# GpSimd's order in the first experts' pass: all gathers, then ten scatters, then the weight folding, and row fetches moved to queues 8 to 13

**Trace summary.** One profiled execution on the slowest core, in us unless ns is written; L12 is line 12 of the kernel. 1 busy time (PEld: TensorE's weight loads), 2 busy tenths in 40 slices (PEclk: granted clock), 3 DMA queues, 4 the chain that ended last, 5 costly groups with the idle time before them and its releaser, 6 DMA issues. The chain is left out here.

```text
span 950.4 us, 26099 instructions
## 1 busy us (share of the span) xinstructions
PE 844.9 (89%) x10838; PEld 745.0 (78%) x10838; DVE 549.0 (58%) x1688; ACT 384.9 (40%) x798; POOL 482.4 (51%) x585
## 2 busy tenths in 40 slices
PE   8579959999958789999999889997887899999996
PEld 6469959999947566677768766775665799999996
DVE  6845635555536683658386754474554366666662
ACT  5334423444304333266336633562353344444441
POOL 2779999255640002284218822883345444435667
PEclk9689998999979699999999999999988899999999
DMA  9943874444123020011101120011112644435544
GB/s 314 149 126 83 270 239 134 129 127 128 60 62 83 2 50 20 5 23 41 29 4 33 32 86 26 20 42 56 35 40 73 220 128 146 128 121 112 119 82 41
DMA packets 75458, 85.96 MB, mean 90 GB/s; under 512 B 9751, under 2 KB 62147, under 8 KB 74316
## 3 DMA queue, kind: packets, MB, share of 16 engines
q1 hardware_dynamic: 61132, 63.74, 22.9%
q0 software_dynamic: 14208, 20.55, 9.5%
HBM read 46.70 MB, written 34.01 MB: 85 GB/s over the span
## 5 line engine op out<-in xcount | busy, mean ns | idle before, releaser
L998 DVE TENSOR_TENSOR e_hid<-e_sg,e_pu 128x320 f32<-128x320 f32 x256 | 124.8, 488 | 173.9 <-ACT e_sg L939 152.5
L939 ACT ACTIVATE e_sg<-e_pg 128x320 f32<-128x320 f32 x256 | 112.0, 438 | 211.2 <-PE e_pg L896 210.9
L282 POOL DMA_INDIRECT queue<-wide_rows,slot x64 | 66.5, 1039 | 68.0 <-DVE slot L478 16.7
L894 PE MATMUL e_pg<-e_xlo,e_whi 128*128 128x320 f32 x256 | 97.1, 379 | 0.8 <-DVE e_xlo L961 0.8
L882 PE MATMUL e_po<-e_expert,e_hid 128*128 128x128 f32 x640 | 84.6, 276 | 1.3 <-DVE e_hid L998 1.3
L882 PE MATMUL e_po<-expert,e_hid 128*128 128x128 f32 x640 | 84.3, 274 | 0.0
L882 PEld LDWEIGHTS e_po<-e_expert,e_hid 128*128 128x128 f32 x640 | 80.7, 193 | 1.8 <-DVE e_hid L998 1.8
L882 PEld LDWEIGHTS e_po<-expert,e_hid 128*128 128x128 f32 x640 | 80.3, 191 | 0.1
L895 PE MATMUL e_pg<-e_xhi,e_wlo 128*128 128x320 f32 x256 | 80.1, 313 | 0.0
L896 PE MATMUL e_pu<-e_xhi,e_whi 128*128 128x320 f32 x256 | 79.8, 312 | 0.0
L896 PE MATMUL e_pg<-e_xhi,e_whi 128*128 128x320 f32 x256 | 79.8, 312 | 0.0
(11 more groups left out here) (352 smaller groups left out, 2118.7 us busy)
## 6 DMA issues: line engine op xcount, KB each, us to landing
expert<-wexp_in SPq DMA_DIRECT2D x14, 512.0 KB, 4.1
e_expert<-wexp_in SPq DMA_DIRECT2D x14, 512.0 KB, 4.2
line<-blank SPq DMA_DIRECT2D x3, 1310.0 KB, 6.5
e_xs<-queue SPq DMA_DIRECT2D x12, 327.5 KB, 4.8
e_xs<-line SPq DMA_DIRECT2D x6, 647.5 KB, 6.4
expert<-wexp_in SPq DMA_DIRECT2D x14, 256.0 KB, 2.8
e_expert<-wexp_in SPq DMA_DIRECT2D x14, 256.0 KB, 3.4
queue<-blank SPq DMA_DIRECT2D x2, 1310.0 KB, 10.0
```

The lines of the kernel that those rows point to most:

```text
L282: pool.indirect_dma_start(io.queue, bass.IndirectOffsetOnAxis(ap=k.slot[:, j, 1:2], axis=0), k.xn[:, j, :], None, bounds_check=SLOTS - 1, ...
L894: pe.matmul(out, whi[par][:, i, fs], xlo[par][:, cols], start=True, stop=False)
L939: act.activation(sg[n % 2][:], pg[n % 2][:, 0:HALF], ACT.Silu).then_inc(silued, 1)
L998: dve.tensor_tensor(hid[q % 2][:, f, c * HALF:c * HALF + HALF], sg[n % 2][:], pu[n % 2][:, 0:HALF], ALU.mult).then_inc(hidden, 1)
```

**Timings so far.**

| what | value |
|---|---|
| median of 3 timed runs | 951.91 us (948.93 to 954.05) |
| profiled execution: its time, and its span in the trace | 952.21 us, 950.4 us |
| TensorE busy, mean granted clock | 89%, 0.95 |
| GpSimd busy | 51% |
| GpSimd's first gather of queue 3, last gather of queue 7 | start 69.88 us, 135.30 us |
| spacing of gathers with nothing between them | 1.25 us |
| gathers: from issue to landing, longest between 100 and 150 us | 7.5 us |
| end of the folding on GpSimd | 169.3 us |
| granted TensorE clock, 132 to 145 us and 140 to 152 us | 0.73, 0.65 |
| first VectorE instruction of the attention | 277.90 us |

**Computes.**

```python
for k in range(TOP_K):                       # 2 choices
    eid, ew = top_k_idx[:, k], top_k_probs[:, k]
    pos = position of the token in its expert's list; valid = pos < capacity   # 8 experts x 640
    disp = zeros(E, capacity, D).at[eid, pos].add(where(valid, x, 0))
    gate = silu(einsum('ecd,efd->ecf', disp, wi_gate))      # D = 128, F = 512
    up   = einsum('ecd,efd->ecf', disp, wi_up)
    expert_out = einsum('ecf,edf->ecd', gate * up, wo)
    out += where(valid, ew * expert_out[eid, pos], 0)
x = x + 0.5 * ffn(layernorm(x))
x = x + attention(layernorm(x))
x = x + 0.5 * ffn(layernorm(x))
```

**Modification.** GpSimd issues the gathers of queues 0 to 7 one queue after the other (queue 0's last two tiles and up to queue 7, each from queue 4 on behind the transposes that free its buffer), then the ten remaining scatters in one run, and then the whole folding. The fetches of rows are given out as 3, 3, 3, 3, 3, 1, 0, 0 behind queues 8 to 15, where it was 2, 2, 2, 2, 2, 2, 4, 0. Their number stays 16.

```diff
-        SENT_WITH = (0, 0, 0, 0, 2, 2, 3, 3)
+        FETCHED_WITH = (3, 3, 3, 3, 3, 1, 0, 0)
...
             if raw:
-                folding = raw.folding(pool, k, folded)
-                for q in range(3):
+                for q in range(E):
                     pick(q)
-                sent = EARLY
-                for q in range(3, E):
-                    rows_read(pool, q - NX)
-                    for n in range(CT):
-                        pick_rows(pool, io.table, k, q, rows_of(q), n, n + 1, picked[q % NX])
-                        next(folding)
-                    for _ in range(SENT_WITH[q]):
-                        send(sent, sent + 1)
-                        sent += 1
-                        next(folding)
-                assert sent == NT
-                for _ in folding:
+                send(EARLY, NT)
+                for _ in raw.folding(pool, k, folded):
                     pass
                 pool.wait_ge(queued, 16 * NT)
                 all_stored(pool, 0)
                 pool.wait_ge(blanked, 16 * 2)
                 for q in range(E, NQ):
                     keep_tiles(CT * q, CT * q + CT)
-                    if q < LAST:
-                        fetch(2 * (q - E), 2 * (q - E) + (2 if q < LAST - 1 else 4))
+                    fetch(sum(FETCHED_WITH[:q - E]), sum(FETCHED_WITH[:q - E + 1]))
                 pool.wait_ge(k.fetched, 16 * 2 * GRP)
```

**Estimate beforehand.** TensorE was taken as busy without gaps in the first experts' pass except where rows come late. The sum was 951.9 - 12.5 (stall and lower clock) - 4.6 (end of pass) = 934.8 us; predicted 935, range 930 to 941 us.

**Effect.** The kernel now needs 1.4% less time.

The kernel now takes 937.84 us (median of 10 runs, 934.61 to 942.35) where the one before takes 951.92 (10 runs beside it): 14.1 us less, ratio 0.9858 with a 95% interval of 0.9833 to 0.9883. The profiled execution took 939.81 us, with a span of 937.7 us and a mean granted clock of 0.949.

What follows compares the result with a forecast made beforehand.

Steps and rivals of the forecast that it cites:

- The main cause: First experts' pass: TensorE waits 9.71 us on table gathers, the last issued at 135.30 us, rows due at about 132.9.
- The size of the stall and the lower clock behind it: First experts' pass: 9.9 us for the late rows plus 2.6 us for the lower clock, 12.5 us removed.
- The folding stays hidden: GpSimd, first pass: folding ends near 170 us as before, ahead of the first delivery due about 174 us.
- The feared case: Folding finishes so late that deliveries fill four row buffers and TensorE stalls: about 957 us; slower by over 0.5%: 0.02.
- The end of the pass: Four row fetches ahead of the last five deliveries; without late fetches, 4.6 us less before attention can start.
- A third fetch: GpSimd: a third row fetch per expert costs 1.28 us, fitting in 1.54 us idle before the next expert's delivery.
- that attention and the second pass would shift as a whole: After the first pass: attention and second pass unchanged, so the 12.5 and 4.6 us would reach the end in full.
- the 17.1 us forecast: Whole kernel: 12.5 us from the stall and its lower clock plus 4.6 us from the end of the pass.

**Why the prediction was right, and which step was off.**

**The main cause: queue 7's rows were gathered too late.** GpSimd issued the first experts' gathers in turn with scatters and pieces of folding, so the last gather went out at 135.3 us, although TensorE needed the rows at about 133. It stood idle for 9.71 us. With gathers first the last one goes out at 100.4 us, the transposes start at 133.4 us with no wait, and VectorE ends the pass 12.0 us earlier. The new order alone took 943.07 us against 952.32 (ratio 0.9907) and started the attention 12.1 us earlier.

**The size of the stall and the lower clock behind it: right.** I had put 9.9 + 2.6 = 12.5 us on them. Measured are 12.0, or 12.4 if one allows for the start of the pass, which lay 0.4 us later in this execution (queue 3's transposes at 84.73 us for 84.37). After the idle time the granted clock had averaged 0.65 between 140 and 152 us, a mix of its levels of 1.2 and 2.4 GHz; from 132 to 176 us it is now 1.00 (2.4 GHz), as the stage view of the changed kernel shows (PE, PEld, DVE, ACT and POOL busy, granted clock, DMA share, GB/s):

```profile
132.00:145.00 13.00, 13.00 (x101) 12.92 (x100) 7.73 (x20) 5.64 (x13) 13.00 (x31) 1.00 0.69 234
145.00:176.00 31.00, 31.00 (x242) 30.91 (x241) 19.07 (x47) 13.33 (x31) 25.56 (x39) 1.00 0.57 176
```

**The folding stays hidden: right.** It was to end near 170 us with the first delivery due at 174. It ends at 169.8 us, and the first delivery comes at 174.64 us after 4.84 us of idle time on GpSimd. The feared case, deliveries so late that the row buffers fill, did not come near.

**What I had not named: contention.** I put the late rows down to the late issue alone. Beside the gathers SyncE clears an array in DRAM in four writes of 1.3 MB, one of them issued at 132.6 us. With these clears moved behind later queues, and nothing else changed, the wait at queue 7 fell from 9.71 to 6.23 us, because the last gather's way to landing fell from 7.5 to 4.0 us. The sum was not hurt, since the early gathers escape both: none of them takes longer than 3.9 us in the changed kernel. The Trainium skill, DMA: Bandwidth & Descriptors, section "Queues, rings and completion order", says that each DMA engine takes turns between the queues that have work for it, a packet at a time; by that rule a gather beside a large write lands later, and the two runs agree (7.5 us beside the clear, 4.0 without it).

**The end of the pass: right mechanism, 0.5 us too large.** Four row fetches stood ahead of the last five deliveries. I had put 4.6 us on moving them; the stretch from VectorE's last copy to the attention shrank by 4.1 us (8.7 to 4.6). A third fetch did fit ahead of the next queue's first delivery: GpSimd's idle time there went from 1.54 to 0.31 us. The missing 0.5 us is that the last delivery starts 1.8 us after VectorE's last copy and not 1.3 as I had put it: the last copies come 0.9 us apart and the deliveries 1.28, so they still queue up. The new spread alone started the attention 3.7 us earlier and took 949.04 us against 952.32.

**The step that failed: that attention and the second pass would shift as a whole.** Attention starts 16.1 us earlier, but the median gained 14.1 and the profiled execution 12.7. The program from there to the end is the same, and it took this long in three profiled executions (stage view, from the start of attention to the end; same columns), first of the kernel before, then of the changed one, then with the new order alone:

```profile
277.90:950.40 672.50, 606.36 (x9064) 517.11 (x9064) 394.96 (x1150) 279.21 (x557) 294.21 (x354) 0.96 0.25 65
```

```profile
261.80:937.70 675.90, 611.74 (x9064) 521.50 (x9064) 393.18 (x1150) 278.97 (x557) 295.24 (x354) 0.95 0.24 64
```

```profile
265.76:938.20 672.44, 606.76 (x9064) 517.29 (x9064) 394.77 (x1150) 279.30 (x557) 293.95 (x354) 0.96 0.25 65
```

The same 9064 matmuls were busy for 606.4, 611.7 and 606.8 us, and the stretch took 672.5, 675.9 and 672.4 us, at a clock of 0.96, 0.95 and 0.96; VectorE, ScalarE and GpSimd were busy alike within 2 us.

Where the 3.4 us went can be read from GpSimd, which issues the same instructions in all these kernels. Nearly all of it is lost in the last part of the attention, between two of its scatters: one about 370 us after the start of attention, the other about 460. Before, they start at 648.24 and 737.35 us:

```profile
648.24 0.97 POOL L282 DMA_INDIRECT queue<-wide_rows,slot  x1 [0.30 <-issue]
...
737.35 0.98 POOL L288 DMA_INDIRECT line<-wide_rows,slot  x1 [0.30 <-issue]
```

The stage view from the one to the other (same columns), in this order: the kernel before, the changed one, the new order alone, the new spread of the fetches alone, the gathers ahead of the scatters but a piece of folding left behind each transfer, and the kernel before with only the clears moved:

```profile
648.24:737.35 89.11, 73.65 (x1551) 58.29 (x1540) 45.04 (x189) 31.45 (x59) 35.65 (x36) 0.92 0.16 54
632.64:725.07 92.43, 81.95 (x1564) 64.60 (x1556) 45.16 (x189) 31.33 (x59) 35.66 (x36) 0.85 0.16 52
635.89:725.23 89.34, 74.17 (x1550) 58.59 (x1540) 45.02 (x189) 31.44 (x59) 35.63 (x37) 0.92 0.16 54
644.03:735.52 91.49, 77.18 (x1564) 62.19 (x1556) 45.00 (x189) 31.23 (x59) 35.58 (x36) 0.90 0.16 53
639.28:731.78 92.50, 81.00 (x1552) 63.80 (x1545) 45.11 (x189) 31.31 (x59) 35.65 (x36) 0.83 0.16 52
643.39:734.51 91.12, 80.99 (x1551) 63.65 (x1544) 44.94 (x189) 31.34 (x59) 36.02 (x36) 0.83 0.16 53
```

The work in it is nearly the same (1550 to 1564 matmuls). It takes 89.1 and 89.3 us in the two executions with a granted clock of 0.92, and 91.1 to 92.5 us in the four with 0.83 to 0.90. So the time given back goes with TensorE's clock in an unchanged stage, though not in proportion. No run changes the clock there by itself, so that it is the cause is not shown.

Is that part of the change? In the profiled execution with the new order alone it does not appear: its 12.1 us all arrive at the end. But that execution, 940.0 us, is the fastest of its five, and their median of 943.07 us lacks 2.9 of the 12.1 us too. The two kernels that keep the old order take 2.4 us (fetches moved) and 2.0 us (clears moved) longer in that stage, so the new order is not needed for a loss there; by the end only 0.5 and 0.6 us of it are left. Against this stands a comparison of the medians, an estimate since each start of attention is known from one execution: the median less the start of attention is 674.4 us before (952.32 - 277.90), 674.9 and 675.0 in the kernels with the old order and either the fetches or the clears moved, and 676.0, 676.5 and 677.3 in the three that gather first. Executions of one kernel differ by 5 to 8 us. Whether an earlier start of the attention makes a lower clock likelier there, or these executions happened to have it, these runs leave open.

Of the 17.1 us forecast, 14.1 arrived. About 1.0 of the 3.0 us that are missing were never gained (attention starts 16.1 us earlier and not 17.1), and 2.0 were lost behind the start of attention. That the forecast of 935 us still lies close to the median of 937.84 owes nothing to errors that cancel: all of them point the same way.

**What to carry to other kernels.**

When one engine issues transfers and does its own arithmetic, put the transfers in order of their due times and the arithmetic behind them: hold the start of the last issue plus the landing time against the moment at which the rows are needed, queue by queue. Use the loaded landing time for it (7.5 us here for a gather beside a 1.3 MB clear, 3.0 as the median). Look also at what stands ahead of the last transfer of a stage: four fetches that could have gone earlier held the next stage up by 4 us.

**What the runs showed of the hardware beyond that.**

- A gather of 128 rows of 524 bytes (131 float32 values; 67 KB) takes GpSimd 0.95 us and one follows the other at 1.25 us; it landed after 3.0 us in the median. The Trainium skill, DMA: Bandwidth & Descriptors, section "Anatomy of one DMA — SWDGE (gpsimd) path", gives a fit of 2.0 us plus bytes over 436,000 per us for a transfer from GpSimd. That would be an estimate of 2.15 us here; the trace, 3.0 us, decides, and under contention 7.5.
- Work that GpSimd does in one run is not slower or faster as a whole than the same work between transfers: the folding ended at 169.3 us before and at 169.8 us after.
- With the folding left between the transfers, a load of a queue (327.5 KB) was used 3.1 us after its issue; the DMA engines were 3% busy between 144 and 145 us, as it went out, and five other transfers, a clear among them, were issued 0.4 to 2.9 us behind it. Behind a clear in the changed kernel the same load took 8.3 us from issue to landing, with no wait, as it is issued at 134.19 us and due at 145.5.
